# The last groups of edges of a graph network layer, staggered by one group

### What does this kernel compute?

```python
h = relu(_layernorm(x))
xf = layernorm(h @ ntm_w.T + ntm_b, norm_g, norm_b)
i, j = src, dst
cat = concatenate((xf[i], xf[j], rbf @ rtm_w.T + rtm_b), axis=-1)
m = gelu(layernorm(cat @ l1_w.T + l1_b, ln_g, ln_b), approximate=False) @ l2_w.T + l2_b
agg = segment_sum(m, j, num_segments=6250)
return x + agg @ mtn_w.T
```

### What was edited?

From group 99 on, each group's two half additions are placed among the scalings of the group ahead: addition of half 0, scaling of half 0 ahead, addition of half 1, scaling of half 1 ahead, and then the group's own root. ScalarE's squares of those groups go to a buffer of their own (`sq_v`) instead of the GELU's. Sums and messages go by single groups rather than by pairs, and those of group 103 lie in another bank of PSUM (`last_ps`). VectorE adds the messages of groups 100, 101 and 102 at new places in its order, and the tile of group 103 that holds no edges is left out. `HEAD_PAIRS, TAIL_PAIRS` set a loop that runs only where edges were missed by the windows.

```diff
-HEAD_PAIRS, TAIL_PAIRS = 2, 2
+HEAD_PAIRS, TAIL_PAIRS = 2, 4
...
+        sq_v = x_v[:, 0:2 * GT, :].rearrange("p (s t) (a f) -> p s (t a) f", s=4, a=2)
...
+        last_ps = oht_ps[:, 0:2 * WIN]
...
+        def tiles_of(g, a):
+            return slice(a * HALF, min((a + 1) * HALF, REAL_TILES - g * GT))
...
+        def late_sum_ps(g):
+            return last_ps[:, 0:WIN] if g == GROUPS - 1 else win_ps[:, g % 2, 0:WIN]
+        def late_msg_ps(g):
+            return last_ps[:, WIN:2 * WIN] if g == GROUPS - 1 else msg_ps(g % 2)
...
-                    t = slice(a * HALF, (a + 1) * HALF)
-                    unread = EDGE_TILES - REAL_TILES if isinstance(p, int) and (p, h, a) == (PAIRS - 1, 1, 1) else 0
-                    dve.wait_ge(gathered[par][h][a],
-                                (gathered_by(g, True) if results else HALF * slot_loaded(p, par)) - 16 * unread)
-                    nc.vector.tensor_tensor(
-                        z[:, par, h, t, :],
-                        pre_ps[:, h, :].rearrange("p (t f) -> p t f", t=GT)[:, t, :],
-                        gath[:, par, h, t, :], ALU.add).then_inc(sum_ready, 1)
+                    add_half(p, par, h, a)
+            def add_half(p, par, h, a):
+                t = slice(a * HALF, (a + 1) * HALF)
+                unread = 0
+                if isinstance(p, int) and p == PAIRS - 1:
+                    t = tiles_of(2 * p + h, a)
+                    unread = (a + 1) * HALF - t.stop
+                dve.wait_ge(gathered[par][h][a],
+                            (gathered_by(2 * p + h, True) if results else HALF * slot_loaded(p, par)) - 16 * unread)
+                nc.vector.tensor_tensor(
+                    z[:, par, h, t, :],
+                    pre_ps[:, h, :].rearrange("p (t f) -> p t f", t=GT)[:, t, :],
+                    gath[:, par, h, t, :], ALU.add).then_inc(sum_ready, 1)
+            def add_early(g, a):
+                dve.wait_ge(pre_ready, g + 1)
+                dve.wait_ge(gelu_ready, 2 * g - 6)
+                add_half(g // 2, g // 2 % 2, g % 2, a)
+            def normalise_half(g, a):
+                par, h, t = g // 2 % 2, g % 2, tiles_of(g, a)
+                dve.wait_ge(nt_step, NT_STEPS * (g + 1))
+                for i in range(t.start, t.stop):
+                    ins = nc.vector.scalar_tensor_tensor(
+                        z[:, par, h, i, :], z[:, par, h, i, :], nt[:, 1, 2 * h * GT + i:2 * h * GT + i + 1],
+                        lng_ps, ALU.mult, ALU.mult)
+                ins.then_inc(norm_step, 1)
+                dve.wait_ge(norm_step, 2 * g + a + 1)
+                nc.vector.tensor_tensor(
+                    z[:, par, h, t, :], z[:, par, h, t, :],
+                    lnb_ps.unsqueeze(1).to_broadcast([P, t.stop - t.start, FEAT]), ALU.add).then_inc(z_ready, 1)
+            def rstd(g):
+                for n in range(NT_STEPS):
+                    rstd_step(g // 2, g // 2 % 2, g % 2, n)
...
-            def late_pair(p, par):
-                add_gathered(p, par, 0, True)
+            def late_pair(g):
+                one_hot(g + 2, (g + 2) % 4, True)
+                rstd(g)
+                one_hot(g + 3, (g + 3) % 4, True)
+                add_early(g + 1, 0)
+                normalise_half(g, 0)
+                add_early(g + 1, 1)
+                add_sums(g - 2, 0)
                 for h in range(2):
-                    one_hot(2 * p + 2 + h, (2 * par + h + 2) % 4, True)
-                for n in range(NT_STEPS):
-                    rstd_step(p, par, 0, n)
-                normalise(p, par, 0, False)
+                    count_diagonal(g + h, h, (g + h) % 4)
+                add_sums(g - 1, 1)
+                normalise_half(g, 1)
+                if results:
+                    add_x_unit(dve, g // 2 - UNIT_LAG, g // 2 % 2 ^ 1, 0)
+                rstd(g + 1)
+            def last_pair():
+                g = GROUPS - 2
+                add_early(g, 0)
+                for a in range(2):
+                    normalise_half(g - 1, a)
+                add_early(g, 1)
+                add_last_messages(g - 2)
+                rstd(g)
+                add_early(g + 1, 0)
+                add_last_messages(g - 1)
                 for h in range(2):
-                    add_sums(2 * p - 2 + h, h)
-                for h in range(2):
-                    count_diagonal(2 * p + h, h, 2 * par + h)
-                add_gathered(p, par, 1, True)
-                for n in range(NT_STEPS):
-                    rstd_step(p, par, 1, n)
-                normalise(p, par, 1, False)
+                    count_diagonal(g + h, h, (g + h) % 4)
                 if results:
-                    add_x_unit(dve, p - UNIT_LAG, 1 - par, 0)
-            def last_pair():
-                p, par = PAIRS - 1, 1
-                for h in range(2):
-                    add_gathered(p, par, h, True)
-                    if h == 1:
-                        if results:
-                            add_x_unit(dve, UNITS - 3, own_slot(UNITS - 3), 0)
-                        add_last_messages(2 * p, 0)
-                    for n in range(NT_STEPS):
-                        rstd_step(p, par, h, n)
-                    normalise(p, par, h, False)
-                    if h == 0:
-                        for before in range(2):
-                            add_sums(2 * p - 2 + before, before)
-                        for now in range(2):
-                            count_diagonal(2 * p + now, now, 2 * par + now)
-                        if results:
-                            add_x_unit(dve, UNITS - 4, own_slot(UNITS - 4), 0)
-                add_last_messages(2 * p + 1, 1)
+                    add_x_unit(dve, UNITS - 4, own_slot(UNITS - 4), 0)
+                normalise_half(g, 0)
+                add_early(g + 1, 1)
+                normalise_half(g, 1)
+                rstd(g + 1)
+                for a in range(2):
+                    normalise_half(g + 1, a)
+                add_last_messages(g)
+                if results:
+                    add_x_unit(dve, UNITS - 3, own_slot(UNITS - 3), 0)
+                add_last_messages(g + 1)
                 if results:
                     for u in range(UNITS - 2, UNITS):
                         add_x_unit(dve, u, own_slot(u), 0)
-            def add_last_messages(turn, h):
-                start = window_start(GROUPS - 2 + h)
-                dve.wait_ge(msg_ready, turn + 1)
-                dve.wait_ge(agg_added, turn)
+            def add_last_messages(g):
+                start = window_start(g)
+                dve.wait_ge(msg_ready, g + 1)
+                dve.wait_ge(agg_added, g)
                 window = acc[:, bass.ds(start, WIN)]
-                nc.vector.tensor_tensor(window, window, msg_ps(h), ALU.add).then_inc(agg_added, 1)
+                nc.vector.tensor_tensor(window, window, late_msg_ps(g), ALU.add).then_inc(agg_added, 1)
...
                 normalise(p, par, 0, True)
-                normalise(p, par, 1, False)
+                if isinstance(p, int) and p == PAIRS - 3:
+                    for a in range(2):
+                        add_early(2 * p + 2, a)
+                        normalise_half(2 * p + 1, a)
+                else:
+                    normalise(p, par, 1, False)
...
+            def late_squares(g, a):
+                act.wait_ge(sum_ready, 2 * g + 1 + a)
+                par, h = g // 2 % 2, g % 2
+                for t in range(*tiles_of(g, a).indices(GT)):
+                    ins = nc.scalar.activation(sq_v[:, g % 4, t, :], z[:, par, h, t, :], ACT.Square,
+                                               accum_out=ssum[:, par, 2 * h * GT + t:2 * h * GT + t + 1])
+                if a == 1:
+                    ins.then_inc(ssum_ready, 1)
+            def late_gelu(g, a):
+                act.wait_ge(agg_ready, g - 1)
+                act.wait_ge(z_ready, 2 * g + 1 + a)
+                t = tiles_of(g, a)
+                nc.scalar.activation(gel[:, g % 2, t, :], z[:, g // 2 % 2, g % 2, t, :], ACT.Gelu).then_inc(gelu_ready, 1)
...
+                gelu(p, par, 0)
+                if isinstance(p, int) and p == PAIRS - 3:
+                    act.wait_ge(ssum_ready, 2 * p + 2)
+                    for a in range(2):
+                        late_squares(2 * p + 2, a)
+                        late_gelu(2 * p + 1, a)
+                else:
+                    gelu(p, par, 1)
+            def last_sums(g):
+                act.wait_ge(agg_ready, g + 1)
+                act.wait_ge(msg_ready, g - 1)
+                nc.scalar.activation(win_sum[:, g % 2, :], late_sum_ps(g), ACT.Copy).then_inc(sums_copied, 1)
+            def late_pair(g):
                 for h in range(2):
-                    gelu(p, par, h)
-            def last_sums(turn, h):
-                act.wait_ge(agg_ready, turn + 1)
-                act.wait_ge(msg_ready, 2 * PAIRS - 2)
-                nc.scalar.activation(win_sum[:, h, :], win_ps[:, h, 0:WIN], ACT.Copy).then_inc(sums_copied, 1)
```

(104 more changed lines are left out.)

### What did one profiled run look like?

One profiled execution on the slowest core, in us unless ns is written; L12 is line 12 of the kernel. 1 busy time (PEld: TensorE's weight loads), 2 busy tenths in 40 slices (PEclk: granted clock), 3 DMA queues, 4 the chain that ended last, 5 costly groups with the idle time before them and its releaser, 6 DMA issues.

```text
span 1077.4 us, 21423 instructions
## 1 busy us (share of the span) xinstructions
PE 865.7 (80%) x5667; PEld 794.1 (74%) x5667; DVE 894.3 (83%) x3360; ACT 651.2 (60%) x2573; POOL 789.0 (73%) x845
## 2 busy tenths in 40 slices
PE   4896798868888878888898888788888788777774
PEld 2675797767777778887787778688888677767663
DVE  5778688888988997998898899799889789868873
ACT  3884576556675667666667566666666646454441
POOL 7776777777777777777777777777777777777760
PEclk9998668787986896788778688878778866866765
DMA  9867323323333333333333333333333333332320
GB/s 233 260 193 209 85 79 86 83 83 84 89 84 86 88 89 85 87 88 87 86 88 87 83 90 90 84 84 89 90 85 89 86 86 88 87 86 80 83 73 21
DMA packets 85545, 105.36 MB, mean 98 GB/s; under 512 B 27044, under 2 KB 67640, under 8 KB 85416
## 3 DMA queue, kind: packets, MB, share of 16 engines
q0 software_dynamic: 27616, 58.71, 21.1%
q1 hardware_dynamic: 56696, 45.01, 14.2%
q10 hardware_dynamic: 1104, 0.18, 0.1%
HBM read 90.95 MB, written 12.88 MB: 96 GB/s over the span
## 4 chain that ended last, share of the span: by engine, by line
POOL 56%; issue 20%; DVE 11%; DMA 2%; PE 1%; ACT 1%; DVEq 1%; POOLq 0%; ACTq 0%
POOL gath L480 56%; DVE z L615 3%; DVE z L601 2%; DMA gath<-p_table,src_all 1%; PE agg_ps L918 1%; DVE z L550 1%; DVE nt L572 1%; DVE onehot L497 1%; DVE nt L570 1%; DVE nt L568 1%; ACT gel L768 0%; DVEq L504 0%; DVE nt L565 0%; DVE diag L521 0%; DMA p_table<-gel 0%
## 5 line engine op out<-in xcount | busy, mean ns | idle before, releaser
L480 POOL DMA_INDIRECT gath<-p_table,src_all x767 | 724.1, 944 | 236.7 <-issue 231.4
L918 PE MATMUL agg_ps<-onehot,gel 128*128 128x80 f32 x1664 | 258.5, 313 | 92.6 <-ACT gel L786 87.7
L918 PEld LDWEIGHTS agg_ps<-onehot,gel 128*128 128x128 f32 x1664 | 239.2, 223 | 119.1 <-issue 71.0
L768 ACT ACTIVATE gel<-z 128x128 f32<-128x128 f32 x832 | 244.8, 299 | 68.5 <-DVE z L550 53.7
L786 ACT ACTIVATE gel<-z 128x512 f32<-128x512 f32 x208 | 129.2, 628 | 239.2 <-DVE z L601 237.2
L911 PE MATMUL pre_ps<-win_q,edge_t 128*128 128x128 f32 x1664 | 254.1, 320 | 15.1 <-ACT edge_t L753 7.3
L911 PEld LDWEIGHTS pre_ps<-win_q,edge_t 128*128 128x128 f32 x1664 | 245.5, 235 | 18.7 <-ACT edge_t L753 9.8
L615 DVE SCALAR_TENSOR_TENSOR z<-z,nt,agg_ps 128x128 f32<-128x128 f32 x832 | 255.0, 341 | 2.1 <-issue 0.2
L550 DVE TENSOR_TENSOR z<-pre_ps,gath 128x512 f32<-128x512 f32 x192 | 125.3, 683 | 96.4 <-DMA gath<-p_table,src_all 86.9
L768 ACT ACTIVATION_READ_ACCUMULATOR gel<-z 128x1 f32 x832 | 158.7, 191 | 0.0
L601 DVE TENSOR_TENSOR z<-z,agg_ps 128x512 f32<-128x512 f32 x208 | 142.8, 687 | 3.7
(11 more groups left out here) (126 smaller groups left out, 942.5 us busy)
## 6 DMA issues: line engine op xcount, KB each, us to landing
edge_t<-in_rbf_t SPq DMA_DIRECT2D x104, 128.0 KB, 2.3
gath<-p_table,src_all POOLq DMA_INDIRECT x767
x_u<-in_x SPq DMA_DIRECT2D x51, 121.0 KB
out<-out_u SPq DMA_DIRECT2D x51, 121.0 KB
x_s<-in_x SPq DMA_DIRECT2D x12, 512.0 KB, 6.5
win_q<-q_table SPq DMA_DIRECT2D x104, 40.0 KB
p_table<-gel SPq DMA_DIRECT2D x12, 256.0 KB, 3.9
q_table<-x_s SPq DMA_DIRECT2D x12, 256.0 KB, 3.3
```

The source lines that it names most:

```text
L480: pool.indirect_dma_start(out=gath[:, par, h, t, :], out_offset=None, in_=p_table, in_offset=bass.IndirectOffsetOnAxis(ap=(src_all[:, g * ...
L768: ins = nc.scalar.activation(gel[:, h, t, :], z[:, par, h, t, :], ACT.Square, accum_out=ssum[:, par, 2 * h * GT + t:2 * h * GT + t + 1])
L918: return nc.tensor.matmul(win_ps[:, h, 0:WIN], gel[:, h, t, :], onehot[:, slot, t, :], start=start, stop=(t == GT - 1), skip_group_check=True)
```

### How fast was the old version?

| what | value |
| --- | --- |
| time, median of 3 runs | 1077.47 us (1077.31 to 1078.95) |
| the profiled execution: its own time, its span | 1079.2 us, 1077.4 us |
| DVE (VectorE) busy | 894.3 us, 83% |
| PE (TensorE) busy | 865.7 us, 80% |
| POOL (GpSimd) busy | 789.0 us, 73% |
| ACT (ScalarE) busy | 651.2 us, 60% |
| chain that ended last | POOL 56%, issue 20%, DVE 11% |

### What was predicted before the run?

GpSimd's gathers were taken to bound the kernel until the last gather, and the change to act on the stretch behind. 1077.4 us less 8.9 saved plus 1.8 given back made 1070.3 us, range 1068.3 to 1072.8.

### Did it help?

Change in run time: -0.31%.

The changed kernel takes 1075.02 us (median of 10 runs, 1072.60 to 1075.72) where the kernel before took 1077.62 us beside it (10 runs, 1077.31 to 1079.33): a ratio of 0.9969, 95% interval 0.9960 to 0.9978. It is faster, by 2.6 us; 7.1 us had been forecast, and the time lies above the range of 1068.3 to 1072.8 us.

The account below looks back on a forecast made before the run.

Parts of the forecast that it names:

- The last gather ends when it did: On GpSimd, gathers issue one behind the other; the last was to end at 1045.84 us as before.
- two waits of 1.97 us: On VectorE behind the last gather, two waits for ScalarE's squares, 1.97 us each, were to leave the path.
- a stretch of 4.0 us: On VectorE, waits and side work from last addition (1054.54) to message's addition end (1058.50), 4.0 us, were to leave the path.
- The last group's padded tile: In the last group, leaving this tile out of addition, scaling, GELU and sums was to save an estimated 1.0 us.
- 0.7 us of squares: Given back: the root of group 102 was still to wait about 0.7 us for its second squares.
- 0 to 2 us for the message of group 101: Given back: with TensorE's sums taking 3.70 us, this message might hold VectorE 0 to 2 us, say 1.1.
- The strongest way to the other side: Three groups' sums exposed before VectorE's message additions return 3 x 3.70 us, giving about 1081.4 us; slower had chance 0.04.

### Why was the prediction right in its direction and wrong in its size?

The main cause of the small gain: the new order took 7.2 us of waits out of VectorE's way and put 7.8 us of others in it, of which two, 3.23 and 1.99 us, had not been foreseen. What is left of the gain, 2.2 us in the tail, is smaller waits that went, side work that now lies in the wait for the last message, and the shorter last group. With only the result of unit 47 (a unit is 121 finished nodes) put ahead of the products of group 103 on TensorE the kernel took 1071.1 us instead of 1075.0, and with the load of the last 79 rows of `x` put behind all gathers as well 1069.2 us. That is 1.1 us under the 1070.3 us forecast.

- *The last gather ends when it did, since no wait ahead of the gathers changes.* This held: GpSimd goes on issuing one gather every 1.25 us in both profiles. The ends of the last gather, 1045.84 and 1043.72 us, are as far apart as VectorE's additions for group 99 ahead of the change, and another execution of the old order, with only the load moved, had that end at 1044.24 us: two executions of the same order differ by 1.6 us. The sum began from 1077.4 us, the span of an execution whose own time was 1079.2 us; that this is near the median time of 1077.6 us is luck.
- *The squares run while VectorE works, so two waits of 1.97 us and a stretch of 4.0 us leave its path.* The first wait is gone, and the second became one of 1.20 us (0.7 had been set for it): for group 102 both scalings of the group ahead stand between the two half additions, so only a message's addition covers its second squares. The stretch of 4.0 us is gone. This part of the forecast was right in mechanism and near in size.
- *The last group's padded tile is worth 1.0 us.* This was too much: on VectorE the shorter half saves 0.5 us, and the stretch behind its last shift shrank by 0.1 us. Against that, three small waits of 1.7 us together, which the forecast had not counted, became one of 0.46 us.
- *Given back: 0.7 us of squares and 0 to 2 us for the message of group 101, 1.8 us in all.* This is the step that failed: 7.8 us came back. The wait for the message was inside its bounds, 1.42 us, and did not grow when VectorE came 3.9 us earlier. But the list was too short. It followed VectorE's scalings and messages, and put at nothing, without a reason, the other things that VectorE's queue meets on its way.
- The first that was missed is the addition of `x` to unit 47. In the new order VectorE comes to it at 1033.2 us, while its result lies in TensorE's queue behind the products of group 103, which began at 1032.41 us, since the one-hot matrix they need was copied by ScalarE only behind the squares of group 101. The wait was 3.23 us. With the result made ahead of those products it was nothing, and the kernel gained 3.9 us.
- The second is the gathers. It was assumed, without being said, that rows are there soon after their gather was issued. VectorE began to add those of group 99 1.6 us after their last gather's end (1005.01 to 1006.64 us); those of group 101 landed 4.3 us after it (1024.98 to 1029.24 us), and VectorE, earlier now than in the old order, stood 1.99 us for them. The load of the last 79 rows of `x` ran beside them until about 1028.5 us. With unit 47 first and that load moved some 10 us later it was group 102 that waited, 1.37 us; with it behind all gathers no group did, and 2.0 us more were gained than with unit 47 first alone. In the old order the same edit of the load, which moved it some 19 us there, to the end of the gathers, changed nothing (a ratio of 0.9996).
- *The strongest way to the other side, that the sums of three groups stand exposed at the 1.2 GHz level.* It did not come about. TensorE was at that level from 1040 to 1070 us (granted clock 0.50), and one group's sums took 3.67 us, but up to the last message VectorE waited for that of one group only, 1.42 us.

What stays open: the load was never moved alone behind all gathers, so its share without the other edit is known only as far as the wait of 1.99 us goes; with only the load put behind the loads of units 50 and 49, some 15 us later, the kernel took 1073.4 us (1071.3 to 1075.9), which is not clear of the changed kernel's 1075.0 us (1072.6 to 1075.7). That the load holds the gathers is shown by moving it away. That it is one of the 16 DMA engines that carries the load, with a part of each gather queued behind it there, is argued from its 5.5 to 6.3% share, not shown. The Trainium skill's "DMA: Bandwidth & Descriptors", section "Why a DMA increments its semaphore by 16 and not by 1", says that a transfer is split over the largest number of engines up to 16 that divides its slowest dimension on both sides; for 79, a prime, that makes one engine, by estimate. The same section says that a transfer on the software path (the gathers' queue is `software_dynamic`) has landed only when all 16 engines have posted. The trace agrees with both as far as it goes, with that share and with gathers that land late while the load lasts.

### What carries over to other kernels?

When an engine is made to run earlier, go through everything in its queue from there on, side work too, and ask of each item when its own producer can have it ready; a small side result behind a large product in another engine's queue cost more here, 3.23 us, than any single wait that had been counted. An engine that is brought closer to its input also begins to feel transfers that had cost nothing before, so look at what shares the DMA engines with the last inputs. And where two edits each shorten the path alone and no more together, look whether one has moved its cost to the next consumer before calling them the same cost.

### What did the runs show of the hardware?

A load of only 79 rows (79 KB) was under way for about 4 us in the changed kernel (80 packets from about 1024.5 to 1028.5 us), some 20 packets a microsecond, and a gather beside it landed 4.3 us after its end. With the load put behind all gathers VectorE added the same rows 1.9 us after that end without a wait. In the changed kernel the DMA engines as a whole had a busy share of only 0.24 to 0.26 from 1025 to 1029 us, with the load under way. The mean busy share told nothing of it; the share of one queue did.

The products of group 103 took 3.14 us in the changed kernel, where the granted clock went from 1.00, the 2.4 GHz level (1031 to 1033 us), to 0.54, for the most part the 1.2 GHz level (1033 to 1035 us), under them after TensorE had waited 2.26 us. They took 2.05 us where unit 47 went first and the granted clock was 1.00 from 1031 to 1037 us.
